# Order of squaring, normalising and the mean square in the projection of a fused attention block

## The diff under test

On ScalarE the normalising of the pair in front moves behind the squares of the second unit of a pair; it was between the squares of the first and the second unit. On VectorE the sum of the two turns of pair j - 2 comes before the mean square of pair j; it came after it. No instruction is added or dropped, and no wait is changed.

```diff
@@ ScalarE, body @@
                 for n in range(PAIR):
                     g, par = PAIR * pair + n, n % 2
                     m = n // 2 - LAG + 1
-                    if n % 2 == 1 and rot_kind(kind, 2 * m):
-                        normalize(pair, m)
                     if kind == 0:
...
                     else:
                         square_sums(pair, n)
+                    if n % 2 == 1 and rot_kind(kind, 2 * m):
+                        normalize(pair, m)
                     split_next(pair, n)
@@ VectorE, body @@
                         if rot_kind(kind, 2 * m):
                             turn_by_sin(pair, m, side_of(rot_kind(kind, 2 * m)))
+                        if rot_kind(kind, 2 * m):
+                            add_turns(pair, m)
                         if kind > 0:
                             mean_squares(pair, j)
-                        if rot_kind(kind, 2 * m):
-                            add_turns(pair, m)
                     if kind or n >= TILES:
                         split_next(pair, n)
```

## The program it belongs to

```python
q = jnp.einsum('bsd,ed->bse', x, Wq).reshape(bsz, seqlen, HQ, D)   # HQ 32, D 128
k = jnp.einsum('bsd,ed->bse', x, Wk).reshape(bsz, seqlen, HK, D)   # HK 8
v = jnp.einsum('bsd,ed->bse', x, Wv).reshape(bsz, seqlen, HK, D)
q = _rmsnorm(q, q_norm_w)      # t * rsqrt(mean(t * t) + EPS) * w
k = _rmsnorm(k, k_norm_w)
q = _rope(q, pos)              # [t1 * cos - t2 * sin, t2 * cos + t1 * sin]
k = _rope(k, pos)
```

## Where the time went without the edit

| | before |
|---|---|
| time, median of 3 runs | 2526.46 us (2523.2 to 2530.99) |
| the profiled execution: time, span | 2528.0 us, 2526.2 us |
| TensorE busy | 2327.1 us (92%) |
| VectorE busy | 1739.2 us (69%) |
| ScalarE busy | 1646.9 us (65%) |
| GpSimd busy | 1004.7 us (40%) |
| mean granted TensorE clock | 0.985 |

### One profiled run, no edit

The page is one execution under the profiler, slowest core; times in us unless marked ns, Lnnn a source line. Parts: engine busy times, 40 slices in busy tenths (PEclk is TensorE's granted clock), DMA queues, the critical chain, the costliest instruction groups (busy, mean ns, idle before and its releaser), DMA issues. The chain is left out here.

```text
span 2526.2 us, 54024 instructions
## 1 busy us (share of the span) xinstructions
PE 2327.1 (92%) x15264; PEld 2067.3 (82%) x15264; DVE 1739.2 (69%) x3873; ACT 1646.9 (65%) x4618; POOL 1004.7 (40%) x1080
## 2 busy tenths in 40 slices
PE   8998888884689999999999999999997999999998
PEld 7876667663589999999999999999996677777776
DVE  4377777777578888888898989989886422222222
ACT  4466666775578888888888888888886422222221
POOL 0122222222444444444444544544443444444443
PEclk9999999998799999999999999999998999999999
DMA  5233333332788878878788788878885533333331
GB/s 194 85 99 108 108 93 101 100 117 86 257 312 302 290 272 285 272 268 276 266 311 280 268 286 285 296 275 287 295 271 183 175 97 96 98 96 99 96 97 61
DMA packets 418699, 495.29 MB, mean 196 GB/s; under 512 B 35986, under 2 KB 339138, under 8 KB 416068
## 3 DMA queue, kind: packets, MB, share of 16 engines
q1 hardware_dynamic: 372868, 347.19, 42.1%
q0 software_dynamic: 45760, 147.31, 16.8%
HBM read 290.94 MB, written 88.08 MB: 150 GB/s over the span
## 5 line engine op out<-in xcount | busy, mean ns | idle before, releaser
L881 PE MATMUL banks<-a_probsT,a_v 128*128 128x128 f32 x4096 | 545.3, 276 | 37.3 <-DMA a_v<-in_v_rows,a_vrow_now 32.4
L881 PEld LDWEIGHTS banks<-a_probsT,a_v 128*128 128x128 f32 x4096 | 498.8, 192 | 45.2 <-issue 44.3
L783 DVE TENSOR_TENSOR a_kqlo<-a_kqraw,a_kqhi 128x672 fp32r<-128x672 f32 x512 | 436.4, 853 | 38.5 <-ACT a_kqhi L721 38.3
L793 DVE CUSTOM_DVE_ANT_0 a_scores<-banks,a_mask 128x544 f32<-128x544 f32 x512 | 367.8, 718 | 126.3 <-PE banks L842 103.1
L737 ACT COPY a_probsT<-banks 128x512 f32<-128x512 f32 x512 | 301.2, 588 | 151.8 <-PE banks L856 150.6
L721 ACT CAST a_kqhi<-a_kqraw 128x672 fp32r<-128x672 f32 x512 | 381.8, 746 | 23.4 <-DMA a_kqraw<-in_k_cacheT 23.4
L730 ACT ACTIVATE a_probs<-a_scores,a_nmax 128x544 f32<-128x544 f32 x512 | 387.4, 757 | 6.1 <-DVE a_nmax L793 3.3
L840 PE MATMUL banks<-a_kqhi 128*128 128x272 f32 x1024 | 339.5, 332 | 51.8 <-DVE a_kqlo L783 51.8
L481 PE MATMUL banks<-p_wh,p_xh 128*128 128x512 f32 x768 | 306.4, 399 | 62.8 <-DVE p_by_sin L411 55.3
L246 POOL TENSOR_TENSOR p_rinv<-p_mean_sq,p_minus_half 128x8 f32<-128x8 f32 x80 | 137.4, 1717 | 473.9 <-DVE p_rotated L420 366.1
L856 PE MATMUL banks<-a_ident,a_probs 128*128 128x128 f32 x2048 | 308.7, 273 | 15.4 <-ACT a_probsT L737 14.8
(11 more groups left out here) (120 smaller groups left out, 4438.9 us busy)
## 6 DMA issues: line engine op xcount, KB each, us to landing
a_kqraw<-a_kcache SPq DMA_DIRECT2D x880, 128.0 KB
q_scratch<-p_xstage SPq DMA_DIRECT2D x128, 256.0 KB, 2.8
a_kqraw<-q_scratch SPq DMA_DIRECT2D x64, 512.0 KB
o_scratch<-a_oT SPq DMA_DIRECT2D x128, 256.0 KB
f_o_raw<-o_scratch SPq DMA_DIRECT2D x128, 256.0 KB
a_kqraw<-in_k_cacheT SPq DMA_DIRECT2D x144, 128.0 KB
p_wraw<-in_w_all SPq DMA_DIRECT2D x12, 1024.0 KB, 5.6
v_scratch<-p_vout SPq DMA_DIRECT2D x32, 256.0 KB, 2.0
```

The source lines that it names most:

```text
L783: dve.tensor_tensor(kqlo[:, n % RING, :].rearrange("d (j s) -> d j s", s=PSIZE), kqraw[:, par, :, n % HK, :], kqhi[:, n % RING, :].bitcast ...
L793: dve.tensor_tensor_reduce(scores[:, par, :].rearrange("q (a k) -> q a k", a=2), ps[:, 2 * par:2 * par + 2, 0:HALF_KEYS], mask[:, (n // HK ...
L881: last = pe.matmul(ps[:, OUT_BANK + half, P * place:P * place + P], v[:, b_par, j, D * (n % HK):D * (n % HK) + D], probsT[:, par, j, :], s ...
```

## A guess before measuring

A ring of waits of 6.37 us bounds the K and Q pairs, then TensorE at 5.39 us. 80 x (6.42 - 5.39) = 82 us, less 6 and 3, gives 73 us off 2526.5: 2453 us, range 2443 to 2480.

## Timing with the edit

Run time went down by 2.9%.

| | before | after |
|---|---|---|
| time, median | 2528.72 us (2523.2 to 2531.82, 4 runs) | 2454.28 us (2447.87 to 2457.39, 4 runs) |
| span of the profiled execution | 2526.2 us | 2449.9 us |
| TensorE busy | 2327.1 us (92%) | 2316.7 us (95%) |

The ratio is 0.9705, with a 95% interval of 0.9676 to 0.9734: the change makes the kernel 2.9% faster, some 74 us.

What follows compares the result with a forecast made beforehand.

Steps and rivals of the forecast that it cites:

- closed ring: In the projection of K and Q, waits in series from one mean square to the next set the period: 6.37 us.
- The new limit: In the projection of K and Q, TensorE becomes the limit at 5.39 us a pair; VectorE needs about 5.2 us.
- The ring is cut twice: In K and Q, adding the turns (1.23 us) moves beside ScalarE's squares; the next pair's squares run before normalising (2.15 us).
- the ring that remains: In K and Q, three VectorE turns and the transposition, power, normalising over two pairs: about 9 us, 4.5 us a pair.
- The part of GpSimd's wait: In K and Q, GpSimd waits for the added turns (1.23 us) before overwriting its buffer with the power (1.64 us).
- The sum: Total gain over the 80 pairs of K and Q: 82 us, less about 6 and about 3 us, giving 73 us.
- the first pairs: At the start of K and Q, pairs already run near full pace: about 6 us less gain.
- weight splits: In K and Q, pairs where the weight split makes VectorE the longer one: about 3 us less gain.
- The other side: In K and Q, later normalising leaves TensorE without free banks: 0.3 us more a pair, 2550 us; slower 0.03.

## Looking back

### Why the prediction was right

**The main cause.** In the kernel before, mean square (VectorE), sum of the turns (VectorE), power (GpSimd), normalising and the squares of the next pair's second unit (ScalarE) made a closed ring of 6.37 us. It set the pace of the 80 pairs of K and Q, while TensorE needs 5.4 us a pair. In about every fourth pair the ring was 6.70 us, as the power started behind a split of the weights on VectorE and took 1.96 us and not 1.64 us; hence the mean of 6.45 us. The change opens the ring, and the pace goes from 6.45 to 5.44 us a pair, which is 79.8 us over 79 steps. The time fell from 2528.72 to 2454.28 us. That the ring set the pace, and not TensorE, is shown by the kernel before with a third of its matmuls left out: it kept 6.44 us a pair, and in the projection only the V part ahead of the pairs got shorter, by 29.7 us.

**The new limit.** The prediction said that TensorE would set the pace at 5.39 us, with VectorE close behind at about 5.2 us. In the trace after, TensorE has 355 matmuls in 80 us (5.41 us a pair) and waits for no turn; the starts of its pairs are 5.44 us apart, as a count in a window also takes in matmuls that cross its edges. With a third of the matmuls left out, the changed kernel ran at 5.24 us a pair, with VectorE busy for 76.7 of 80 us. Both levels came within 0.05 us of the forecast.

**The ring is cut twice.** That both cuts are there is right: moving the sum alone shortened the ring to 5.17 us, and moving the normalising alone gave TensorE's full pace. But they don't add up. The normalising moved alone brings the whole kernel down to TensorE's 5.44 us a pair. The sum moved alone comes close, at 5.63 us: its ring is under TensorE's period only in the pairs without a weight split, and 5.83 or 6.20 us in the four of eight that have one. In time, the sum alone gave 2459.26 us, the normalising alone 2451.16 us, both 2454.28 us. So for the time the reordering on VectorE is all but superfluous once ScalarE's is made. The prediction didn't say so, and its sum did not need it: it counted the gain once, down to TensorE's pace. The forecast of 4.5 us a pair for the ring that remains wasn't tested: VectorE is full at 5.24 us before such a ring could show.

**The part of GpSimd's wait.** The prediction described the sum as standing in the ring because GpSimd waits for it. That holds only in part. With this wait taken out and both orders kept, the ring fell by 0.27 us only, to 6.10 us, and the kernel to 2495.23 us. The power, started beside the sum, took 2.58 us and not 1.64 us. So it is the place of the sum right behind the mean square that costs, with or without the wait; moving it into the time in which VectorE waited for the squares anyway takes it out.

**The sum.** The prediction took 82 us, less 6 us for the first pairs that already ran at full pace, less 3 us for weight splits: 73 us. In the traces TensorE gained 71.2 us, and the spans differ by 76.3 us. So the total was nearly right, but by deductions that were off and a term that was left out. The deductions came to 82 - 71.2 = 11 us rather than 9. The 3 us for weight splits did not occur: the splits delayed VectorE (it waited 19.4 us in 340 for ScalarE's part of the split) but never TensorE, whose pairs start 5.44 us apart throughout. The first pairs were put too low: nine pairs, and not six, took hardly more than that already in the kernel before (49.4 us for the nine), which is some 9 us not to be gained. The rest is mostly that K itself began 1.4 us later (97.6 us after 96.2 us), of which no run shows the cause. The term left out is a gain: VectorE trails TensorE by less at the end, 11.5 us after 16.9 us, which is 5.4 us more. That the forecast of 2453 us lies 1 us from the median of 2454.28 us is in part luck.

**The other side.** The feared late release of the banks did not come: the first turn by the sine came 3.2 us later (114.2 after 111.0 us), of which 1.4 us is the later start of K and 1.8 us the later normalising (from K's first matmul to the first turn 16.6 us after 14.8 us), but with four pairs of banks no matmul waited for it.

### What to carry to other kernels

When no engine is full and each waits for another, follow one wait round until it comes back to its start, and add up what stands in series: that sum is the period, and only what leaves the ring shortens it. Look for instructions in an engine's queue that could run while it waits anyway, and put the other instructions behind the one that the ring needs. Before adding up the worth of two cuts, compare the ring after each with the next limit: here one of them alone reached it, and the other came within 0.2 us a pair.

### What the runs showed of the hardware

GpSimd's power of 128x8 elements takes 1.64 us alone, and 2.58 us when it is started 0.14 us behind the start of VectorE's sum of 128x1024 elements with both inputs in SBUF; it then ends 1.49 us after the sum, and the sum keeps its 1.23 us.

The same is seen beside VectorE's split of the weights, also with both inputs in SBUF. In the kernel before, a split that was running when the power started lengthened it:

```profile
439.44 0.68 DVE L328 TENSOR_TENSOR p_wl<-p_wraw,p_wh 128x512 fp32r<-128x512 f32 x1
439.65 1.96 POOL L246 TENSOR_TENSOR p_rinv<-p_mean_sq,p_minus_half 128x8 f32<-128x8 f32 x1 [4.74 <-DVE p_rotated L420]
```

It ended at 441.61 us, 1.49 us after the split, as it ended 1.49 us after the sum. 20 of the 80 powers of this trace are lengthened so, to between 1.88 and 1.97 us. In the changed kernel with 8 of 12 matmuls it is the same: a power that started at 389.94 us, behind a split that ran from 389.77 us for 0.68 us, took 2.01 us and ended 1.50 us after the split.

A split that began behind the power's start lengthened nothing, and was not lengthened itself, neither 0.81 us behind it in the trace after the change nor 0.08 us behind it in the kernel before (there the power ran from 446.35 us for 1.64 us; the last row is the split):

```profile
416.26 1.64 POOL L246 TENSOR_TENSOR p_rinv<-p_mean_sq,p_minus_half 128x8 f32<-128x8 f32 x1 [3.15 <-DVE p_mean_sq L390]
417.07 0.69 DVE L328 TENSOR_TENSOR p_wl<-p_wraw,p_wh 128x512 fp32r<-128x512 f32 x1 [0.88 <-ACT p_wh L265]
...
446.43 0.69 DVE L328 TENSOR_TENSOR p_wl<-p_wraw,p_wh 128x512 fp32r<-128x512 f32 x1 [0.21 <-ACT p_wh L265]
```

So in these traces what VectorE runs at the power's start decides, and not what overlaps with it later. The likely reading, argued and not isolated here, is that the power needs what it shares with VectorE only in its first tenth of a microsecond or so.

In the kernel before with 8 of 12 matmuls the granted clock of TensorE, on average over a window, lay between 0.85 and 0.91 of full speed from 240 to 560 us. There TensorE's matmuls wait for the turns far longer than in the kernel before, 143.9 us against 55.3 us in the whole projection; in that kernel the clock was 1.00 in the same part (a window, with the columns stretch, length, busy time and instructions of PE, PEld, DVE, ACT and POOL, granted clock, DMA share, GB/s):

```profile
240.00:320.00 80.00, 60.11 (x203) 44.67 (x202) 63.32 (x70) 54.76 (x299) 22.00 (x13) 0.85 0.31 93
```

The pace per pair, set by the ring, stayed the same at the lower clock, 6.44 us against 6.45 us.
